# Units 0 and 1 in further PSUM banks, the last graph in halves of its nodes, small products on GpSimd, orders rewritten

## The diff under test

Unit 0's r gate goes to bank `ps_in1` and unit 1's z gate to `ps_p1`, so that the state products of unit 1 need not wait for the gates of unit 0; the gathers of units 0 to 2 share `ps_p0`. In the closing part graph 3 is worked on in two halves of its nodes from `new_part` to the result, each half with banks of its own. The product of the closing norm's shift moves from VectorE (one step) to a negation on VectorE and a product on GpSimd, and graph 2 takes ScalarE's fused step in place of center and scale. The store of graph 1 is issued by ScalarE. `nhi_first` and `nlo_first` become one semaphore for each graph. The orders of all four engines are rewritten; that of the loads stays.

```diff
         ps_p, ps_in = [bank("ps_p0"), bank("ps_p1")], [bank("ps_in0"), bank("ps_in1")]
+
+
+        r_bank, z_bank = [ps_in[1]] + [ps_r] * (UNITS - 1), [ps_z, ps_p[1]] + [ps_z] * (UNITS - 2)
+        p_bank = [ps_p[0]] * 3 + [ps_p[k % 2] for k in range(3, UNITS)]
         u_bank = [ps_in[0], ps_t, ps_t, ps_t, ps_t]
         unite_after = [None, 3, 5, 9, 13]
-        end_t, end_g, end_y = [ps_t, ps_t, ps_in[0], ps_in[1]], ps_p * 2, [ps_hn, ps_r, ps_t, ps_z]
+        end_t, end_g, end_y = [ps_t, ps_t, ps_in[0]], [ps_p[0], ps_p[1], ps_p[0]], [ps_hn, ps_in[1], ps_t]
+
+        last_t, last_g, last_y = [ps_r, ps_z], [ps_p[1], ps_p[0]], [ps_z, ps_r]
 
 
...
-            for c in (0, 1, 2, 3):
+            def store(c):
                 if c < 2:
                     sp.wait_ge(y_by_pool[c], 1)
                 else:
-                    sp.wait_ge(y_by_dve[c], 1)
+                    sp.wait_ge(y_by_dve[c], K if c == LAST else 1)
                 sp.dma_start(out[c], y[c][:]).then_inc(stored, 16)
+
+            store(0); store(2); store(3)
             sp.wait_ge(stored, 16 * B)
 
         @block.tensor
...
-                    pe.wait_ge(nhi_first, c + 1)
+                    pe.wait_ge(nhi_first[c], 1)
                     pe.wait_ge(edge_done[c], 1)
                 else:
                     pe.wait_ge(t_hi, k + 1)
-                if k >= 2:
+                if 1 <= k <= 2:
+                    pe.wait_ge(p_lo_done, k)
+                if k == 3:
+                    pe.wait_ge(z_done, 2)
+                if k >= 4:
                     pe.wait_ge(p_lo_done, k - 1)
                 for i in range(K):
-                    nc.tensor.matmul(ps_p[k % 2][:, 0:N], tile(n_hi[c], i), edge[c][:, i * N:(i + 1) * N],
+                    nc.tensor.matmul(p_bank[k][:, 0:N], tile(n_hi[c], i), edge[c][:, i * N:(i + 1) * N],
                                      start=(i == 0), stop=False)
...
+            def flip_last(t):
+
+                pe.wait_ge(h_done, UNITS + t)
+                pe.wait_ge((r_done, z_done)[t], UNITS)
+                nc.tensor.transpose(last_t[t][:, 0:P], tile(h[LAST], t), ident[:]).then_inc(hend_ready[LAST], 1)
 
...
+            def conv_g_last(t):
+                pe.wait_ge(in_adj_t[LAST], 16)
+                pe.wait_ge(h2_by_act[LAST], 1)
+                pe.wait_ge(end_by_dve[LAST], H2_TILE1)
+                pe.wait_ge(g_done[1 + t], 1)
+                for i in range(K):
+                    a = i * N + t * P
+                    last = nc.tensor.matmul(last_g[t][:, 0:P], tile(h2[LAST], i), adjts[LAST][:, a:a + P],
+                                            start=(i == 0), stop=(i == K - 1))
+                last.then_inc(last_g_ready[t], 1)
+
...
-            warm_up(12); flip(0); warm_up(4); z_h(0); r_h(0); warm_up(1); unite(0); gather_hi(0); gather_lo(0)
-            flip(1); hn(0); gather_hi(1); r_hi(0); r_lo(0); z_p(0); new_p(0); flip(2); gather_lo(1); r_h(1)
-            z_h(1); r_hi(1); gather_hi(2); hn(1); r_lo(1); z_p(1); new_p(1); flip(3); gather_lo(2); r_h(2)
...
-            flip_end(1); r_h(19); r_hi(19); r_lo(19); hn(19); z_h(19); new_p(19); z_p(19); flip_end(2)
-            keep_up(7); flip_end(3); conv_g(0); conv_g(1); conv_y(0); conv_g(2); conv_y(1); conv_g(3); conv_y(2)
-            conv_y(3)
+            warm_up(10); flip(0); warm_up(4); r_h(0); hn(0); flip(1); gather_hi(0); gather_lo(0); unite(0)
+            z_h(0); r_h(1); z_h(1); gather_hi(1); gather_lo(1); flip(2); r_hi(0); r_lo(0); z_p(0); r_hi(1)
...
+            r_lo(18); new_p(18); gather_hi(19); hn(18); z_h(18); gather_lo(19); z_p(18); flip_end(1); hn(19)
+            r_h(19); r_hi(19); r_lo(19); z_h(19); z_p(19); new_p(19); flip_end(2); keep_up(2); conv_g(0)
+            keep_up(1); flip_last(0); conv_y(0); flip_last(1); conv_g(1); conv_g(2); conv_y(1); conv_y(2)
+            conv_g_last(0); conv_g_last(1); conv_y_last(0); conv_y_last(1)
...
+            def conv_y_last(t):
+                pe.wait_ge(in_tail, 16)
+                pe.wait_ge((last_g_by_act, last_g_by_dve)[t], 1)
+                pe.wait_ge(end_by_dve[LAST], X2[LAST][1 - t])
+                nc.tensor.matmul(last_y[t][:, 0:P], tile(g[LAST], t), w_conv, start=True, stop=True).then_inc(
+                    last_y_ready[t], 1)
...
-            reset_gate(19); update_gate(19); candidate(19); relu_h2(0); relu_h2(1); copy_g(0); scale_h2(2, K)
-            copy_g(1); scale_h2(3, 1); scale_y(0); copy_g(2); scale_y(1); copy_g(3)
...
+            reset_gate(18); p_high(19); update_gate(18); candidate(18); reset_gate(19); update_gate(19)
+            relu_h2(0); candidate(19); copy_g(0); relu_h2(1); relu_h2(2); scale_y(0); copy_g(1); copy_g(2)
+            scale_last_h2(); scale_y(1); copy_last_g()
+            store(1)
 
...
+            def copy_last_g():
+                act.wait_ge(last_g_ready[0], 1)
+                nc.scalar.activation(tile(g[LAST], 0), last_g[0][:, 0:P], ACT.Copy).then_inc(last_g_by_act, 1)
...
+            def last_new_part(t):
+                a = tile(ps_in[1], t)
+                dve.wait_ge(z_done, UNITS)
+                dve.wait_ge(n_done, UNITS)
+                nc.vector.scalar_tensor_tensor(a, tile(z_g[LAST], t), 1.0, a, ALU.subtract, ALU.mult).then_inc(zn_done, 1)
+
+            def last_new_h(t):
+                dve.wait_ge(zn_done, UNITS + t)
+                dve.wait_ge(zh_done, UNITS)
+                nc.vector.tensor_tensor(tile(h[LAST], t), tile(zh[LAST], t), tile(ps_in[1], t),
+                                        ALU.subtract).then_inc(h_done, 1)
...
-            stats1(0); moments1(0); add_eps(0); bias_rz(); norm1(0); stats1(1); moments1(1); add_eps(1)
-            t_low(0); stats1(2); first_n_lo(0); moments1(2); edges(0); add_eps(2); negate_mean(2); norm1(1)
-            edges(1); u_low(0); p_low(0); stats1(3); t_low(1); first_n_lo(1); moments1(3); add_eps(3); edges(2)
...
+            stats1(0); moments1(0); add_eps(0); norm1(0); stats1(1); moments1(1); add_eps(1); stats1(2)
+            t_low(0); first_n_lo(0); norm1(1); edges(0); moments1(2); bias_rz(); negate_mean(2); add_eps(2)
+            first_n_lo(1); t_low(1); edges(1); p_low(0); stats1(3); u_low(0); moments1(3); add_eps(3)
...
+            negate_mean2(1); stats2(2); last_new_part(0); moments2(2); last_new_h(0); scale2(2)
+            last_new_part(1); negate_mean2(2); last_new_h(1); last_x2(0); last_x2(1); last_stats2(0)
+            last_stats2(1); moments2(3); scale2(3); center_last(); scale_last_h2(); result(2); copy_last_g()
+            last_result(0); last_result(1)
 
...
+            def shift2_of(c):
+                pool.wait_ge(inv2d_done[c], 1)
+                pool.wait_ge(end_by_dve[c], MINUS_MEAN2[c])
+                nc.gpsimd.tensor_tensor(shift2[c][:], minus_mean2[c][:], inv2d[c][:], ALU.mult).then_inc(shift2_done[c], 1)
...
+            old_part(15); old_part(16); h_low(18); old_part(17); h_low(19); root2(0); old_part(18); add_bias(1)
+            shift2_of(0); old_part(19); root2(1); shift2_of(1); root2(2); shift2_of(2); add_bias(3); root2(3)
+            add_bias(2); add_bias(0); result(0); result(1)
```

More of the change, by code:

```diff
@@ L101, in build @@
         hend_ready, g_ready, y_ready = (by_graph(n) for n in ("hend_ready", "g_ready", "y_ready"))
[L103 to L112, removed]
+        last_g_ready, last_y_ready = [sem(f"last_g_ready{t}") for t in range(K)], [sem(f"last_y_ready{t}") for t in range(K)]
+        v_hi_done, u_hi_done, summed, t_hi, p_hi_done, r_done, z_done, n_done, h_hi_done, last_g_by_act = (
+            sem(n) for n in ("v_hi_done", "u_hi_done", "summed", "t_hi", "p_hi_done", "r_done", "z_done",
+                             "n_done", "h_hi_done", "last_g_by_act"))
+        nhi_first, h0_by_act, h2_by_act, g_done, y_scaled = (
+            by_graph(n) for n in ("nhi_first", "h0_by_act", "h2_by_act", "g_done", "y_scaled"))
+        warm_ready, b_rz_done, u_lo_done, t_lo, p_lo_done, rhn_done, cand_done, zn_done, h_done, last_g_by_dve = (
+            sem(n) for n in ("warm_ready", "b_rz_done", "u_lo_done", "t_lo", "p_lo_done", "rhn_done",
+                             "cand_done", "zn_done", "h_done", "last_g_by_dve"))
+        norm1_by_dve, end_by_dve, y_by_dve = (by_graph(n) for n in ("norm1_by_dve", "end_by_dve", "y_by_dve"))
+        edge_done, nlo_first = by_graph("edge_done"), by_graph("nlo_first")
         ident0, ident_done, const_done, v_lo_done, ved_done, d2_done, join_done, h_lo_done, zh_done = (
@@ L116, in build @@
                              "h_lo_done", "zh_done"))
-        inv1_done, shift1_done, inv2d_done, x3_done, y_by_pool = (
-            by_graph(n) for n in ("shift1_done", "inv1_done", "inv2d_done", "x3_done", "y_by_pool"))
+        inv1_done, shift1_done, inv2d_done, shift2_done, x3_done, y_by_pool = (
+            by_graph(n) for n in ("inv1_done", "shift1_done", "inv2d_done", "shift2_done", "x3_done", "y_by_pool"))
         BY_SCALAR = (2, 3)
```

(142 more changed lines are left out.)

140 lines of the change are left out of this document (61 added, 79 removed).

## What the kernel has to compute

```python
h = relu(layernorm(x))                      # 32 graphs, 256 nodes, 128 channels
A = (adj != 0)
for l in range(5):                          # the gated graph layers
    m   = h @ weight[l]
    agg = einsum('bij,bid->bjd', A, m)
    gi, gh = agg @ w_ih.T + b_ih, h @ w_hh.T + b_hh     # each split in r, z, n
    r, z = sigmoid(i_r + h_r), sigmoid(i_z + h_z)
    n = tanh(i_n + r * h_n)
    h = (1 - z) * n + z * h
x = x + h * nodemask
h = relu(layernorm(x))
d = (sum(adj, -1) + 1e-5) ** -0.5           # the closing graph convolution
x = x + (d * adj * d) @ (h @ w) + bias
```

## The kernel as it stood

| what | before |
|---|---|
| median of 3 runs (lowest to highest) | 83.63 us (83.46 to 83.78) |
| the profiled execution, its own time | 83.66 us |
| span of its slowest core (core 4) | 81.9 us |
| spans of the 8 cores | 80.3 to 81.9 us |
| TensorE matmul busy | 75.8 us (93%) |
| VectorE busy | 63.2 us (77%) |
| ScalarE busy | 58.0 us (71%) |
| GpSimd busy | 43.8 us (53%) |
| TensorE's share of the chain that ended last | 70% |

### One profiled run, no edit

One profiled execution on the slowest core, in us unless ns is written; L12 is line 12 of the kernel. 1 busy time (PEld: TensorE's weight loads), 2 busy tenths in 40 slices (PEclk: granted clock), 3 DMA queues, 4 the chain that ended last, 5 costly groups with the idle time before them and its releaser, 6 DMA issues.

```text
span 81.9 us, 1905 instructions; the slowest of 8 cores (80.3 to 81.9 us)
## 1 busy us (share of the span) xinstructions
PE 75.8 (93%) x578; PEld 72.3 (88%) x578; DVE 63.2 (77%) x200; ACT 58.0 (71%) x163; POOL 43.8 (53%) x68
## 2 busy tenths in 40 slices
PE   4999499999999999999999999999999999879960
PEld 4998379999989999989999999999999999767840
DVE  0449669999879897779878778788788999997150
ACT  6032079978799899968879896697889636468910
POOL 3047265773742937415582459364838127998330
PEclk9999999999999999999999999999999999999998
DMA  0958999300000000000000000000000000000033
GB/s 22 174 154 271 327 318 332 136 8 4 0 4 0 0 0 8 4 0 0 0 0 8 0 0 0 0 0 4 0 8 0 0 0 0 8 0 0 0 127 129
DMA packets 2889, 4.19 MB, mean 51 GB/s; under 512 B 320, under 2 KB 1600, under 8 KB 2880
## 3 DMA queue, kind: packets, MB, share of 16 engines
q1 hardware_dynamic: 2880, 4.07, 16.3%
HBM read 3.55 MB, written 0.52 MB: 50 GB/s over the span
## 4 chain that ended last, share of the span: by engine, by line
PE 70%; DVE 10%; DMA 8%; issue 4%; SPq 3%; ACT 2%; DVEq 0%
DMA wf<-w_first 8%; PE ps_p L223 5%; PE ps_p L233 5%; PE ps_t L210 5%; PE ps_p L323 5%; PE ps_t L191 3%; PE ps_r L252 2%; PE ps_r L262 2%; PE ps_r L253 2%; PE ps_in L267 2%; PE ps_z L262 2%; PE ps_z L267 2%; PE ps_r L263 2%; PE ps_r L251 2%; PE ps_z L263 2%
## 5 line engine op out<-in xcount | busy, mean ns | idle before, releaser
L687 POOL TENSOR_TENSOR zh<-z_g,h 128x256 f32<-128x256 f32 x20 | 14.9, 747 | 14.9 <-ACT z_g L417 14.9
L680 POOL TENSOR_TENSOR h_lo<-h,h_hi 128x256 fp32r<-128x256 f32 x16 | 11.8, 739 | 8.8 <-ACT h_hi L405 8.8
L417 ACT ACTIVATE z_g<-ps_z,b_rz 128x256 f32<-128x256 f32 x20 | 9.5, 476 | 3.1 <-PE ps_z L267 2.8
L557 DVE SCALAR_TENSOR_TENSOR ps_in<-z_g,ps_in 128x256 f32<-128x256 f32 x20 | 8.5, 424 | 3.0 <-ACT ps_in L422 2.6
L544 DVE SCALAR_TENSOR_TENSOR rhn<-ps_hn,wr,r_g 128x256 f32<-128x256 f32 x20 | 9.6, 480 | 1.5 <-ACT r_g L411 0.8
L411 ACT ACTIVATE r_g<-ps_r,b_rz 128x256 f32<-128x256 f32 x20 | 9.5, 473 | 1.6 <-PE ps_r L267 1.5
L422 ACT ACTIVATE ps_in<-ps_in,wr 128x256 f32<-128x256 f32 x20 | 9.0, 448 | 1.6 <-DVE ps_in L551 1.4
L551 DVE TENSOR_TENSOR ps_in<-ps_in,rhn 128x256 f32<-128x256 f32 x20 | 8.5, 427 | 0.9 <-PE ps_in L267 0.6
L233 PE MATMUL ps_p<-edge,n_lo 128*128 128x256 f32 x40 | 9.0, 307 | 0.0
L223 PE MATMUL ps_p<-edge,n_hi 128*128 128x256 f32 x40 | 8.7, 300 | 0.2 <-ACT n_hi L389 0.2
L563 DVE TENSOR_TENSOR h<-zh,ps_in 128x256 f32<-128x256 f32 x20 | 8.2, 411 | 0.2
(11 more groups left out here) (111 smaller groups left out, 254.2 us busy)
## 6 DMA issues: line engine op xcount, KB each, us to landing
adjs<-adj SPq DMA_DIRECT2D x4, 256.0 KB, 7.0
adjts<-adj_t SPq DMA_DIRECT2D x4, 256.0 KB, 7.9
xs<-x SPq DMA_DIRECT2D x4, 128.0 KB, 4.0
out<-y SPq DMA_DIRECT2D x4, 128.0 KB, 1.9
wf<-w_first SPq DMA_DIRECT2D x1, 256.0 KB, 6.8
wm<-w_rest SPq DMA_DIRECT2D x1, 256.0 KB, 7.2
wt<-w_tail SPq DMA_DIRECT2D x1, 196.0 KB, 8.0
wr<-w_recur SPq DMA_DIRECT2D x1, 195.0 KB, 4.0
```

The lines of the kernel that those rows point to most:

```text
L417: nc.scalar.activation(z_g[graph(k)][:], ps_z[:, 0:N], ACT.Sigmoid, bias=b_rz[:, 1:2]).then_inc(z_done, 1)
L557: nc.vector.scalar_tensor_tensor(a, z_g[graph(k)][:], 1.0, a, ALU.subtract, ALU.mult).then_inc(zn_done, 1)
L680: nc.gpsimd.tensor_tensor(h_lo[c][:], h[c][:], h_hi[c][:].bitcast(F32), ALU.subtract).then_inc(h_lo_done, 1)
L687: nc.gpsimd.tensor_tensor(zh[c][:], z_g[c][:], h[c][:], ALU.mult).then_inc(zh_done, 1)
```

## Measured

Run time went down by 0.63%.

| what | before | after |
|---|---|---|
| median of 7 runs (lowest to highest) | 83.46 us (83.1 to 83.84) | 83.15 us (82.64 to 84.2) |
| ratio after to before, 95% interval | | 0.9937 (0.991 to 0.9964) |
| the profiled execution, its own time | 83.66 us | 82.64 us |
| span of the slowest core in it | 81.9 us (core 4) | 80.8 us (core 6) |
| mean span of the 8 cores | 81.11 us | 80.69 us |

The change makes the kernel 0.6% faster, about 0.5 us. 1.1 us were forecast. One run of the kernel after, 84.2 us, was disturbed and is not in the ratio.

What follows compares the result with a forecast made beforehand. TensorE was taken to bound the kernel between its start and its end, with gains only in the idle stretches at either side: 83.63 - 0.5 (start) - 0.6 (end, net) = 82.5 us, range 81.5 to 83.7.

Steps and rivals of the forecast that it cites:

- 0.5 us from the start: Start: work done ahead on graph 1 and unit 0 fills about half of TensorE's idle time, 0.5 us off the path.
- 0.6 net from the end: End: earlier convolution of graph 0 and halves of graph 3, less what is given back, net 0.6 us.
- a new order gives little in the middle: Layers: TensorE is busy all of a 5.00 us stretch and its products stay, so reordering gives little.
- the way to the slower side that was named: Many units: rewritten VectorE and ScalarE lists hold TensorE up, 1.5 us against 1.1 won, 84.0 us; slower by over 0.5%: 0.13.
- the idle 1.05 us ahead of the first weights: Start: TensorE sits idle 1.05 us until the first weights land at 9.86, though graph 0's edges are there at 9.59.
- One reason given for winning only half: Start: VectorE now makes graph 1's edges and two more steps before the united weights' low part; its list is nearly full.
- 0.69 us by the earlier convolution of graph 0: End: with graph 0's convolution ahead of graph 3's flip, TensorE is free when graph 3 arrives, 0.69 us.
- 0.3 by the halves: End: halves of graph 3 overlap copy, product and result, for perhaps 0.3 us more.
- less 0.4: End: split steps and ScalarE's list, with graph 3's scaling behind two copies, give back about 0.4 us.
- The end of the last result is the end of the kernel: End: the forecast followed the closing path to the last result, at 79.77 us before, with no term for the stores.

Runs made afterwards that it cites:

- padded kernel: The kernel before with four unused small tensors ahead of the operands of TensorE's products, moving these by 128 bytes per partition: ratio 1.011, run again 83.52 us, 1.003.
- its control: The kernel before with the same four unused tensors declared behind all others, so that no operand moves: 83.37 us, ratio 1.0018 to the kernel before.

## Looking back

### Why the prediction was half right

The forecast was 82.5 us, 1.1 us less than before: 0.5 us from the start and 0.6 net from the end. Measured were 83.15 us and a ratio of 0.9937, about 0.5 us less, inside the range and in the forecast direction, at half the size. The main cause of the outcome is that the closing computation became 0.78 us shorter (10.07 to 9.29 us from the last gate product to the last result), while 0.50 us of it went back into a tail in which all four outputs leave at once (2.23 to 2.73 us from the last result to the end).

Point by point:

- *TensorE bounds the kernel between start and end, and a new order gives little in the middle.* Right. TensorE is full in the layers in both kernels, with no idle time from 4 us behind the first edges up to the last gate product; the rewritten lists did not hold it up, so the way to the slower side that was named (1.5 us of new stalls) did not occur.
- *At the start the idle 1.05 us ahead of the first weights is filled by half, 0.5 us.* The mechanism was right: graph 1 is normed early, and the gather of unit 0 starts with the edges. The 1.05 us, though, were those of the slowest core alone; over the eight cores TensorE had waited 0.32 us in the mean for these weights, and four of them had waited 0.04 us or less, so the term was read from an extreme. The last gate product moved only from 68.81 to 68.66 us in the mean of the cores. Counted from the start of the edges of graph 0, it came 0.28 us earlier (60.38 to 60.10 us); these edges themselves were 0.13 us later, and whether the new order or the single execution did that is not shown. The step that failed is the unspoken one that the products of the layers would cost the same. Four new small tensors move the states and the gathered values, operands of these products, by 128 bytes per partition, and the products follow each other at 119.6 instead of 118.3 ns. With these tensors declared last, everything else as changed, the stretch from the edges to the last gate product was 59.63 us. So the new start had in fact won 0.75 us of this stretch, more than the 0.5 foreseen, and the addresses took 0.44 to 0.47 of it. One reason given for winning only half does not hold: VectorE made the edges of graph 1 ahead of the low part of the united weights before the change too, and TensorE waits for that low part in neither trace.
- *At the end 0.69 us by the earlier convolution of graph 0, 0.3 by the halves, less 0.4.* The computation came out at 0.78 us where 0.6 was said, with other terms, which the traces give alike on all eight cores. Graph 3's normed state is ready 6.63 instead of 6.50 us behind the last gate product, so 0.13 was given back where 0.4 was said. It then waits 0.26 instead of 0.69 us for TensorE, so 0.43 was won there and not all of 0.69: TensorE is not free when graph 3 arrives, but on the last products of graph 2. From its first convolution product to the last result it takes 2.40 instead of 2.88 us, so the halves won 0.48 where 0.3 was said. The total fits better than its terms: their errors partly cancelled.
- *The end of the last result is the end of the kernel.* This was the step that failed most: the sum stopped at the last result and left out the output. GpSimd's new list puts the bias sums of graphs 2 and 0 behind the last root, so that on the slowest core the results of graphs 0 and 1 are made at 75.88 to 77.29 us, and all four stores are issued between 76.63 and 78.16 us, while the last result ends at 77.79. This core's DMA engines then stand at a busy share of 1.00 for a microsecond in which nothing computes. With the bias sum of graph 0 moved ahead of the last root, the tail fell to 2.15 us and the kernel to 0.9865 of before (0.9837 to 0.9893). With two of the four stores left out it was 2.23 us and 0.9877. With the store that had moved to ScalarE put back on SyncE it stayed at 2.67 us and 0.9922, so the second queue has no part in it. The Trainium skill, page "DMA: Bandwidth & Descriptors", section "Issuing engines are not separate DMA queues", says that all issuing engines end on the same 16 DMA engines; by that rule a second queue could not have relieved the bunch, and the run agrees.

The closing part of the change alone, on the old start and layers, measured 1.0005 of before (0.9982 to 1.0028). Its trace has the same three terms: -0.78 us of computation, +0.32 of tail and +0.3 of slower products, -0.16 us in all. That would be 0.998 of before, at the very edge of the measured interval. What the terms leave open is why 128 bytes matter. The experiments show that the shift does it and how much (0.44 us out, and 0.43 us in when the old kernel is padded), not by which mechanism. Which of the moved tensors counts was not tried. The padded kernel's first run, at 1.011, was also slower than its second, at 1.003, and that difference is not explained.

### What to carry to other kernels

A closing part is done when the last byte has landed, so look at when each output is ready, and not only at the last: here one reordered GpSimd list was worth as much as the whole change. When TensorE is full for most of the span, compare the time of one and the same stretch of its list before and after any change of declarations; here one per cent in the spacing of the products cost 0.44 us, nearly what the whole change won. Split a difference at fixed points on all cores before explaining it, since the slowest core changes from run to run. The same holds for a forecast: an idle stretch read on the slowest core alone, here 1.05 us, can be three times that of the mean core, here 0.32.

### What the runs showed of the hardware

Small tensors declared ahead of the states and the gathered values changed the spacing of the gate products (type fp32r, 256 columns): 118.3 ns with `h_hi0` at byte 90144 of the partition, 119.6 to 119.7 ns at byte 90272, at the same granted clock of 1.00. Over the layers that is 0.43 to 0.44 us. The padded kernel and its control ran on one chip and showed the two spacings side by side.

Four stores of 128 KB that leave within about 1.5 us take longer each: the median from issue to landing was 2.4 us in the changed kernel on core 6, 1.7 on that core before, and 1.8 with the same stores spread out again. The view of the stores on core 6, first of the changed kernel, then with the bias sum moved:

```profile
DMA to landing us min/median/max: 1.8/2.4/2.6
```

```profile
DMA to landing us min/median/max: 1.7/1.8/1.9
```
